# Expert rows added straight into the output tensor, with a row bound and a two-deep order of the adds

**Profile.** The page is one execution under the profiler, slowest core; times in us unless marked ns, Lnnn a source line. Parts: engine busy times, 40 slices in busy tenths (PEclk is TensorE's granted clock), DMA queues, the critical chain, the costliest instruction groups (busy, mean ns, idle before and its releaser), DMA issues.

```text
span 1639.4 us, 35877 instructions
## 1 busy us (share of the span) xinstructions
PE 1469.2 (90%) x12542; PEld 1079.9 (66%) x12542; DVE 1204.6 (73%) x3261; ACT 920.7 (56%) x2526; POOL 627.2 (38%) x761
## 2 busy tenths in 40 slices
PE   3789999999999999999999999999764599999994
PEld 2566776777777677777767777776553366666662
DVE  6478898898989889898988989898763344444442
ACT  4276766767676676767667676766631233333331
POOL 4011333424243342424334242424424355555552
PEclk8889999999999999999999999999876699999997
DMA  8201020120202022020202202010400454333334
GB/s 245 80 3 66 2 78 18 62 79 2 78 2 79 14 66 79 2 78 2 79 14 66 78 2 78 2 59 14 161 33 13 146 132 66 59 56 63 59 59 122
DMA packets 77838, 98.12 MB, mean 60 GB/s; under 512 B 20401, under 2 KB 61377, under 8 KB 77601
## 3 DMA queue, kind: packets, MB, share of 16 engines
q1 hardware_dynamic: 51152, 77.01, 14.2%
q0 software_dynamic: 15680, 18.69, 7.0%
q10 hardware_dynamic: 10832, 0.13, 0.4%
HBM read 64.89 MB, written 35.10 MB: 61 GB/s over the span
## 4 chain that ended last, share of the span: by engine, by line
PE 52%; DVE 32%; ACT 8%; issue 3%; SPq 2%; DMA 1%; POOL 1%; ACTq 0%; POOLq 0%; DVEq 0%
PE S L1298 11%; PE W L963 8%; PE W L965 7%; PE W L964 7%; DVE mx L1483 6%; PE O L1318 6%; PE T L968 5%; ACT prob L798 4%; DVE pTl L1495 3%; PE O L1067 3%; PE S L1041 2%; PE W L968 2%; DVE st_ln L1454 2%; DVE xh L1464 1%; DVE aTl L1473 1%
## 5 line engine op out<-in xcount | busy, mean ns | idle before, releaser
L798 ACT ACTIVATE prob<-S,nm 128x256 f32<-128x256 f32 x512 | 235.5, 474 | 81.4 <-DVE nm L1486 81.1
L643 POOL TENSOR_SCALAR ve_ln<-mv_ln 128x2 f32<-128x2 f32 x64 | 14.3, 223 | 572.2 <-DVE mv_ln L1457 572.1
L791 ACT ACTIVATE pTh<-T 128x512 f16<-128x512 f32 x256 | 139.5, 599 | 102.5 <-PE T L968 102.2
L1298 PE MATMUL S<-GL,xgh 128*128 x568 | 170.8, 383 | 2.7 <-DVE xgl L1786 2.7
L1483 DVE TENSOR_REDUCE mx<-S 128x2 f32<-128x512 f32 x256 | 163.2, 678 | 9.7 <-PE S L1041 9.7
L1495 DVE SCALAR_TENSOR_TENSOR pTl<-T,pTh 128x512 f16<-128x512 f32 x256 | 163.9, 681 | 6.9 <-ACT pTh L791 6.9
L729 POOL DMA_INDIRECT acc_rows<-ysb,tab x71 | 112.3, 1582 | 135.3 <-DMA acc_rows<-ysb,tab 94.5
L807 ACT ACTIVATE prob<-prob,rden 128x256 f32<-128x256 f32 x256 | 116.1, 501 | 70.8 <-DVE p0n L1504 70.8
L968 PE MATMUL T<-ident,prob 128*128 128x128 f32 x1024 | 141.2, 282 | 1.2 <-DVE prob L1510 1.1
L963 PE MATMUL W<-cTh,Wkh 128*128 128x256 f16 x512 | 140.6, 275 | 0.0
L964 PE MATMUL W<-cTl,Wkh 128*128 128x256 f16 x512 | 140.5, 274 | 0.0
(11 more groups left out here) (298 smaller groups left out, 4373.3 us busy)
## 6 DMA issues: line engine op xcount, KB each, us to landing
cx<-in_ctx_dram SPq DMA_DIRECT2D x16, 512.0 KB, 5.0
gst<-in_L_ffn_gating_w_dram SPq DMA_DIRECT2D x16, 512.0 KB, 6.1
gating_split<-gsp SPq DMA_DIRECT2D x16, 512.0 KB, 2.7
GL<-gating_split SPq DMA_DIRECT2D x8, 1024.0 KB
stg<-in_L_xattn_Wkv_dram SPq DMA_DIRECT2D x8, 512.0 KB, 13.6
xl<-in_x_dram SPq DMA_DIRECT2D x16, 256.0 KB, 3.8
lst<-in_L_ffn_linear_w_dram SPq DMA_DIRECT2D x16, 256.0 KB, 5.2
xres<-in_x_dram SPq DMA_DIRECT2D x16, 256.0 KB, 2.7
```

The source lines that it names most:

```text
L791: A(flat(pTh[:, h, :, :]), T[h][:, :], ACT.Copy).then_inc(s_pTh[h], 1)
L798: ins = A(prob[:, h, t, :], S[h][:, t * NTOK:(t + 1) * NTOK], ACT.Exp, bias=nm[:, h, t:t + 1], scale=SM, accum_out=rs[:, h, t:t + 1])
L1298: ins = M(o[:, :], (xgl if n == 2 else xgh)[i % 2][:, k, :], GLflat[:, bass.ds(w, HID)], start=(k == 0 and n == 0), stop=(k == KD - 1 and ...
```

**Old kernel.**

| | before |
|---|---|
| median of three runs | 1633.67 us |
| the profiled execution's own time | 1641.18 us |
| its span | 1639.4 us |
| TensorE busy | 1469.2 us, 90% |
| GpSimd busy | 627.2 us, 38% |
| GpSimd: the 71 adds, busy | 112.3 us, 1582 ns each |
| GpSimd: idle ahead of the adds | 135.3 us, 94.5 us of it until an earlier add landed |
| mean granted TensorE clock | 0.96 of full |

**Reference program.**

```python
_, top_k_idx = jax.lax.top_k(logits, K)                  # K = 2 of E = 8 experts, HID = 512
...
combine = jnp.einsum('blke,blk->ble', indicator, top_k_w)
gate0 = jnp.einsum('bld,ehd->bleh', x, gating_w[:, 0])
gate1 = jnp.einsum('bld,ehd->bleh', x, gating_w[:, 1])
act = jax.nn.gelu(gate0) * gate1
out = jnp.einsum('bleh,ehd,ble->bld', act, linear_w, combine)
...
x = x + jnp.tanh(g_ffn[1]) * _L1_ffn_ref(_layernorm(x, axis=-1), ...)
return x
```

**Patch.** The batches store x3 straight in the output tensor, and the adds go to the output tensor too; acc_rows, the zeroes in its extra rows and the copy at the end are gone. The adds have a row bound of 4095: places that name a row past it are left out. There are two semaphores for landed adds, one for even and one for odd tiles. An add waits for the one two tiles back; it also waits on the semaphore of the tile before it at a value out of a small table, addneed, which VectorE works out: 16 more where the tile's expert differs from that of the tile before, so that the add then waits for the last one too. GpSimd loads this value before each add from the fourth on. At the end SyncE waits for the last two adds.

```diff
@@ -175,7 +175,7 @@
             return es.enter_context(nc.semaphore(name))
 
 
-        acc_d = nc.dram_tensor("acc_rows", [ALL_ROWS, D], FP32, kind="Internal").ap()
+        out_rows = out.rearrange("b n d -> (b n) d")
         x4_d = nc.dram_tensor("x4_rows", [ALL_ROWS, D], FP32, kind="Internal").ap()
         table_d = nc.dram_tensor("routing_table", [TABLE_ROWS, 2], I32, kind="Internal").ap()
         gsplit_d = nc.dram_tensor("gating_split", [NB, P, 2 * KD * HID], FP16, kind="Internal").ap()
@@ -184,7 +184,7 @@
 
         x_v = x.rearrange("b (t p) d -> b p t d", p=P)
         ctx_v = ctx.rearrange("b (t p) d -> b p t d", p=P)
-        acc_v = acc_d[0:NTOKENS, :].rearrange("(b t p) d -> b p t d", p=P, t=TT)
+        out_v = out_rows.rearrange("(b t p) d -> b p t d", p=P, t=TT)
         x4_v = x4_d[0:NTOKENS, :].rearrange("(b t p) d -> b p t d", p=P, t=TT)
         gat_v = gating_w.rearrange("e g (k p) d -> (e g) p k d", p=P)
         lin_v = linear_w.rearrange("e (s k p) d -> (e s) p k d", p=P, k=2)
@@ -348,6 +348,9 @@
         hid = sb("hid", [P, HID])
         aH, aL = sb("aH", [P, HID], FP16), sb("aL", [P, HID], FP16)
         ysb = [sb(f"ysb{i}", [P, D]) for i in range(YS)]
+        addbase = sb("addbase", [P, N_TILES + 1])
+        newexp = sb("newexp", [P, N_TILES])
+        addneed = sb("addneed", [P, N_TILES], I32)
 
 
         def pb(name):
@@ -420,14 +423,14 @@
         s_go, s_lo = sem("gating_out"), sem("linear_out")
         s_bcur = sem("boundaries_picked")
         s_end, s_tiles = sem("batches_done"), sem("tile_steps")
-        s_we, s_add = sem("expert_weights_in"), sem("rows_added")
+        s_we, s_add = sem("expert_weights_in"), [sem("rows_added_even"), sem("rows_added_odd")]
+        s_base, s_need = sem("adds_base"), sem("adds_needed")
         s_tab = [sem(f"table_in{i}") for i in range(TB)]
         s_xg = [sem(f"rows_in{i}") for i in range(XG)]
         s_xp, s_xgh, s_xgl = sem("rows_T"), sem("rows_T_high"), sem("rows_T_low")
         s_g0, s_g1, s_gel, s_act = sem("gate0"), sem("gate1"), sem("gelu"), sem("hidden")
         s_ap, s_ah, s_al = sem("hidden_T"), sem("hidden_T_high"), sem("hidden_T_low")
         s_lin, s_yw = sem("expert_out"), sem("expert_weighted")
-        s_out = [sem("out0"), sem("out1")]
 
         block = es.enter_context(nc.Block())
 
@@ -506,7 +509,6 @@
             sp.dma_start(table_d.rearrange("(p n) c -> p (n c)", p=P),
                          fillt[:, :, :].rearrange("p n c -> p (n c)")).then_inc(s_fill, 16)
 
-            sp.dma_start(acc_d[NTOKENS:ALL_ROWS, :], zrow[:, :]).then_inc(s_x3o, 16)
             sp.dma_start(x4_d[NTOKENS:ALL_ROWS, :], zrow[:, :]).then_inc(s_x4o, 16)
             sp.wait_ge(s_init, 1)
             work = WorkBanks()
@@ -523,7 +525,7 @@
             def rows_out(i, post, work):
                 k, nfull, _ = work.at["win"][0]
                 wait_apart(sp, free[k], nfull)
-                sp.dma_start(pick(acc_v, post.n), x3[:, :, :]).then_inc(s_x3o, 16)
+                sp.dma_start(pick(out_v, post.n), x3[:, :, :]).then_inc(s_x3o, 16)
                 wait_apart(sp, s_nrm["ln4"], post.n + 1)
                 sp.dma_start(pick(x4_v, post.n), x4[:, :, :]).then_inc(s_x4o, 16)
 
@@ -564,7 +566,7 @@
 
             all_steps(sp, [work], step)
             sp.wait_ge(s_end, 1)
-            sp.wait_ge(s_x3o, 16 * (NB + 1))
+            sp.wait_ge(s_x3o, 16 * NB)
             sp.wait_ge(s_x4o, 16 * (NB + 1))
             for c in range(TT * TOPK):
                 sp.wait_ge(s_scat[c], 16 * NB)
@@ -573,12 +575,8 @@
             for e in range(early, E):
                 expert_in(e)
 
-            sp.wait_ge(s_add, 16 * N_TILES)
-            for h in range(2):
-                rows = slice(h * NTOKENS // 2, (h + 1) * NTOKENS // 2)
-                sp.dma_start(out.rearrange("b n d -> (b n) d")[rows, :], acc_d[rows, :]).then_inc(s_out[h], 16)
-            for h in range(2):
-                sp.wait_ge(s_out[h], 16)
+            for i in (N_TILES - 2, N_TILES - 1):
+                sp.wait_ge(s_add[i % 2], 16 * (i // 2 + 1))
 
 
         @block.gpsimd
@@ -711,7 +709,7 @@
 
 
             wait_apart(pool, s_x4o, 16 * (NB + 1))
-            wait_apart(pool, s_x3o, 16 * (NB + 1))
+            wait_apart(pool, s_x3o, 16 * NB)
 
             def gather(i):
                 pool.wait_ge(s_tab[i % TB], 16 * (i // TB + 1))
@@ -721,14 +719,23 @@
 
             for i in range(GATHER_AHEAD):
                 gather(i)
+            pool.iota(addbase[:, :], pattern=[[16, (N_TILES + 1) // 2], [0, 2]], base=0, channel_multiplier=0,
+                      allow_small_or_imprecise_dtypes=True).then_inc(s_base, 1)
             for i in range(N_TILES):
                 if i + GATHER_AHEAD < N_TILES:
                     gather(i + GATHER_AHEAD)
-                at_least(pool, s_add, 16 * i)
+                if i > 2:
+                    if i == 3:
+                        pool.wait_ge(s_need, 1)
+                    need = pool.value_load(addneed[0:1, i:i + 1], min_val=16, max_val=16 * N_TILES)
+                at_least(pool, s_add[i % 2], 16 * (i // 2))
                 pool.wait_ge(s_yw, i + 1)
-                pool.indirect_dma_start(out=acc_d, out_offset=bass.IndirectOffsetOnAxis(ap=tab[:, i, 0:1], axis=0),
-                                        in_=ysb[i % YS][:, :], in_offset=None, compute_op=ALU.add)\
-                    .then_inc(s_add, 16)
+                if i:
+                    pool.wait_ge(s_add[(i - 1) % 2], need if i > 2 else 16)
+                pool.indirect_dma_start(out=out_rows, out_offset=bass.IndirectOffsetOnAxis(ap=tab[:, i, 0:1], axis=0),
+                                        in_=ysb[i % YS][:, :], in_offset=None, compute_op=ALU.add,
+                                        bounds_check=NTOKENS - 1, oob_is_err=False)\
+                    .then_inc(s_add[i % 2], 16)
 
 
         @block.scalar
@@ -1563,7 +1570,7 @@
                     k, nfull, _ = work.at["win"][0]
                     dve.wait_ge(full[k], nfull)
                     dve.wait_ge(s_x2b, post.n + 1)
-                    dve.wait_ge(s_x3o, 16 * (post.n + 1))
+                    at_least(dve, s_x3o, 16 * post.n)
                     V.scalar_tensor_tensor(flat(x3[:, :, :]), W[k][:, :], tgs[:, 2:3], flat(xb[:, :, :]),
                                            ALU.mult, ALU.add).then_inc(free[k], 1)
                     dve.wait_ge(free[k], nfull)
@@ -1779,6 +1786,7 @@
             link(V.tensor_scalar(cf[:, :], cf[:, :], float(P), None, ALU.mult))
             link(V.scalar_tensor_tensor(cf[:, :], ef[:, :], float(EXPERT_ROWS), cf[:, :], ALU.mult, ALU.add))
             V.tensor_copy(row0[:, :], cf[:, :]).then_inc(s_end, 1)
+            link(V.tensor_tensor(newexp[:, 1:], ef[:, 1:], ef[:, 0:N_TILES - 1], ALU.not_equal))
 
 
             def x_low(i):
@@ -1794,12 +1802,16 @@
                 if i >= 2:
                     n = i - 2
                     dve.wait_ge(s_lin, n + 1)
-                    at_least(dve, s_add, 16 * (n - YS + 1))
+                    at_least(dve, s_add[n % 2], 16 * ((n - YS) // 2 + 1))
                     V.tensor_scalar(ysb[n % YS][:, :], Y[:, 0:D], tab[:, n, 1:2].bitcast(FP32), None, ALU.mult)\
                         .then_inc(s_yw, 1)
                 if 1 <= i <= N_TILES:
                     dve.wait_ge(s_ah, i)
                     V.scalar_tensor_tensor(aL[:, :], AP_[:, :], 1.0, aH[:, :], ALU.mult, ALU.subtract).then_inc(s_al, 1)
+                if i == 1:
+                    dve.wait_ge(s_base, 1)
+                    V.scalar_tensor_tensor(addneed[:, 1:], newexp[:, 1:], 16.0, addbase[:, 0:N_TILES - 1],
+                                           ALU.mult, ALU.add).then_inc(s_need, 1)
                 if i < N_TILES:
                     dve.wait_ge(s_g1, i + 1)
                     dve.wait_ge(s_gel, i + 1)
```

**Outcome.** Faster: a run takes 1.1% less time than it did.

The changed kernel takes 1617.12 us (median of four runs, 1615.18 to 1617.62) against 1635.43 us for the kernel before in four runs beside it: a ratio of 0.9887, 95% interval 0.9868 to 0.9906. Two of those four runs of before lay at 1637 us. The forecast was 1620.8 us with 1617.5 to 1625.5 us: the right sign, and a gain larger than the range allowed, if by a little.

A forecast was written before the change was run, and what follows sets the result against it. TensorE was taken to bound the expert stage, so the gain lay at the end: 1.8 us of wait plus 11.7 us of copy, less perhaps 0.2 us. 1633.67 less about 13 gave 1620.8 us, range 1617.5 to 1625.5 us.

The forecast's parts named there:

- The copy was put at 11.7 us: At the kernel's end, copying the whole result takes 11.7 us, from 1624.04 to 1635.7 us; the change removes it.
- 3.7 us more to the span's end: At the kernel's end, 3.7 us pass from the last transfer's landing to the span's end, before and after the change.
- the usual 3.8 us: At the kernel's end, the last add, issued at about 1618.4 us, lands 3.8 us later, at 1622.3 us.
- its wait of 1.8 us for the one before: At the end, the last add waits 1.8 us for the previous landing; this goes if both tiles share an expert.
- 1.8 us less 0.2 us: At the end, 1.8 us gained from the last add's wait, less perhaps 0.2 us for slower issue with the bound.
- The sum of about 13 us: Whole gain, at the kernel's end: 1.8 us of wait plus 11.7 us of copy, 13.5 us, less perhaps 0.2 us.
- TensorE was said never to wait for the landed adds: In the expert stage TensorE is busy all 100.00 us, so letting an add overtake the previous landing brings nothing.
- The strongest way to the other side: Longer add issue, say by 2.5 us, makes GpSimd pace the 71 tiles: about 1656 us; slower had chance 0.04.
- GpSimd's free 2 us: In the expert stage GpSimd works 2.55 us of each 4.55 us tile, leaving 2 us free.
- The flag and the value load: In the expert stage, VectorE's flag arithmetic and GpSimd's value load are hidden, as GpSimd has 2 us free per tile.

**Why the prediction missed, point by point.**

The main cause of the measured outcome is the end of the kernel without its copy. Put back alone in the changed kernel, the copy of 4 MB from the internal tensor to the output costs 11.6 to 12.2 us (1628.75 us against 1617.12 and 1616.54 us), of the 16.2 us between the kernels on one chip. The rest of the end is the shorter way of the last add: from the start of the last weighted tile (ysb) to the landing of the last add 4.04 us instead of 6.06 us. Some 1.9 us more lie in the expert stage. Times of the kernel before are those of its second profile, unless the first is named.

- **The copy was put at 11.7 us, with 3.7 us more to the span's end, which stay.** The net of 11.7 us came out right by luck, as both terms were wrong. The 11.7 us are the median of two landings, 9.2 and 14.3 us in the first profile; the copy is over with the longer one, in the second profile 14.8 us after the first issue, and only 0.5 us then follow. Without the copy the end is not 0.5 but 3.7 us behind the last landing: GpSimd's DRAIN of 6.43 us, the instruction at the end of its program, was hidden under the copy before and now ends last. So 14.8 us went and 3.2 us came back, 11.6 us net; that the new tail has the 3.7 us of the forecast is chance. The Trainium skill, DMA: Bandwidth & Descriptors, Anatomy of one DMA — SWDGE (gpsimd) path, fits a DMA by 2.0 us plus its bytes over 436 GB/s; worked out for the 4.19 MB, an estimate from that page is 11.6 us. The page's fit is for DMAs issued by GpSimd, and the measured 14.8 us of these two from SyncE, between two places in DRAM, decide.
- **The last add was to land in the usual 3.8 us, and its wait of 1.8 us for the one before to go.** The last two tiles hold only table places past the last expert's rows. With the bound all their rows are dropped and they land in 2.7 us, 1.0 us sooner. Of the time between the weighted tile and the last add (1.80 us in the first profile of before, 1.92 us in the second) only about 1.1 us were the wait for a landing. The other 0.8 us pass in any case, and the prediction had them at nothing: 0.79 us in the kernel before where the tile alone held the add (1297.52 to 1298.31 us), 0.88 us in the middle of the changed kernel (1501.37 to 1502.25 us), and 0.83 us at its end (1608.24 to 1609.07 us). The wait itself is gone, as the last two tiles are of one expert. The profile names the landing before as what the last add waited for, but GpSimd's wait ended at 1608.28 us and that landing was complete only at 1608.35 us. Shorter landing and shorter wait together gave 2.0 us, where 1.8 us less 0.2 us had been put down. The shorter landing counts in this sum only because the copy is subtracted behind it: in the changed kernel the last landing comes 3.5 us ahead of the DRAIN's end, so 1.0 us more of it would not have made the kernel longer. The tile and its add, in the kernel before and in the middle of the changed one:

```profile
1297.04 0.48 DVE L1798 TENSOR_SCALAR ysb<-O,tab 128x256 f32<-128x256 f32 x1 [0.20 <-PE O L1318]
1298.31 1.59 POOL L729 DMA_INDIRECT acc_rows<-ysb,tab  x1 [2.13 <-DVE ysb L1798]
```

```profile
1500.89 0.48 DVE L1806 TENSOR_SCALAR ysb<-O,tab 128x256 f32<-128x256 f32 x1 [0.20 <-PE O L1325]
1502.25 1.58 POOL L735 DMA_INDIRECT out_dram<-ysb,tab  x1 [1.68 <-DVE ysb L1806]
```

- **The sum of about 13 us is the step that failed: the end was put too low, and the expert stage at no gain.** The whole end gave 13.6 us: 21.37 us from the last ysb to the span's end before, 7.74 us after. In the expert stage, from its first gating matmul to the last ysb, the kernel before took 329.07 us (328.23 us in its first profile), the changed one 327.18 and 327.00 us. Of the 1.9 us between 329.07 and 327.18 us, 0.66 us are one late gather: TensorE waits 0.42 us for it, until 1318.67 us, and the five tiles around it take 23.43 us instead of 22.77 us. The first profile of before has no such wait. The other 1.25 us are the clock. After TensorE had stood idle for 17.5 us (before) and 16.2 us (after), its first matmuls ran at the lower granted clock. The engines in two stretches, the kernel before first (columns: us, PE, PEld, DVE, ACT and POOL busy; then granted clock, DMA share, GB/s):

```profile
1280.00:1285.00 5.00, 4.54 (x12) 2.01 (x13) 0.60 (x2) 1.89 (x3) 1.05 (x2) 0.50 0.57 163
1285.00:1290.00 5.00, 5.00 (x24) 2.53 (x23) 2.01 (x4) 1.36 (x3) 0.00 (x0) 0.85 0.71 221
```

```profile
1280.00:1285.00 5.00, 4.42 (x14) 2.10 (x15) 0.75 (x2) 1.97 (x3) 1.70 (x3) 0.60 0.60 168
1285.00:1290.00 5.00, 5.00 (x30) 2.85 (x28) 2.55 (x5) 1.53 (x4) 0.00 (x0) 1.00 0.77 231
```

  A mean of 0.85 puts the step from 1.2 to 2.4 GHz at 1286.5 us, and one of 0.60 at 1284.0 us: about 6.0 us after the first gating matmul in the kernel before (5.6 us in its first profile) and 3.5 us in the changed one (3.1 us in its second). Half rate for 2.5 us more costs some 1.3 us, by estimate; the first ysb of the kernel before starts 1.25 us later in the stage. The three profiled kernels without a row bound had 5.6 to 6.0 us there, the five with one 2.7 to 4.0 us. Whether that is the bound's doing or chance was not tried. End and stage make 15.5 us of the 16.2 us. The rest is not explained, and is less than what executions differ by: the expert stage began at 1280.58 and at 1278.96 us in the two profiles of the changed kernel. The base differs as well: the kernel before has medians of 1633.67, 1635.43, 1633.07 and 1632.73 us in its sets of runs.
- **TensorE was said never to wait for the landed adds, so that letting an add overtake brings nothing.** This was true of the kernel before and was shown: the new order alone leaves it at 1633.32 us against 1632.73 us (ratio 1.0006, 0.9996 to 1.0015). It is false inside the change. With the strict order put back in the changed kernel the time is 1638.04 us, 21 us more. Most of this is the row bound. The bound alone makes the kernel before 11 us slower, 1644.26 us, though an add's issue stays at 1.58 us. It puts a MOVE between GpSimd's waits and each add, and from a landing to the start of the next add pass 0.79 us instead of 0.24 us. In a strict chain that adds to 3.8 us or more of landing, and the adds come every 4.75 us where TensorE needs 4.55 us per tile. The strict order put back in the changed kernel has a separate wait as well, with 0.90 us from landing to add and an add every 4.82 us; over 70 intervals the 0.07 us more are some 5 us of the 21 us, by estimate. Late adds make late gathers, and TensorE is busy 97.5 us of 100. The order lets landing and next issue overlap, and the bound's price disappears.
- **The strongest way to the other side was a bound that makes each issue longer by more than GpSimd's free 2 us.** The right suspect in the wrong account. GpSimd's free time was never short (53.48 us busy of 100 with the bound alone). The issue stayed at 1.58 us, and the price of 0.55 us fell on the serial chain landing, next add, landing, whose slack was the 4.55 us of a tile less some 4.1 us.
- **The flag and the value load** cost nothing that shows in the expert stage: TensorE is busy 100.00 us of 100 there.

The Trainium skill, Perfetto Trace Analysis, Identifying Dependency Chains, says that an instruction which waits for several engines may have EventSemaphore instructions put ahead of it. This case's trace agrees, and adds a price: with the new order alone the separate wait sits ahead of each add, and 0.75 us pass from the landing to the add's start.

Why two adds may be in flight at all only within one expert is a matter of shared rows: the Trainium skill, DMA: Bandwidth & Descriptors, Rules for kernel authors, says that an accumulating DMA reads its destination and writes it later with nothing to hold the bytes in between, so that another add landing there is lost. No run here shows such a loss, since every kernel kept the waits between tiles that can share a row.

The overlap did one thing and the missing copy another, and the change needed both: with the bound in and the copy gone but the order strict, the kernel took 1638.04 us, 5 us more than the kernel before (1633.07 us beside it).

**What to carry to other kernels.**

When a chain of DMAs waits for each other, set its period against the period of the engine that paces the stage: landing plus what lies between landing and next issue, and not the issuing engine's busy share. A feature that seems free by busy time (a bound, a register move, one more semaphore) is paid once per link of such a chain. And when a last transfer is taken away, look at what else was still running under it, here a DRAIN of 6.4 us on GpSimd, and take the longest of its parts for its length, not their median.

**What the runs showed of the hardware.**

- An indirect DMA that adds, issued by GpSimd, starts 0.24 us after the landing it waits for when that wait sits on the DMA itself, 0.75 us after it when a separate wait stands ahead, 0.79 us with a register MOVE ahead, and mostly 0.90 us with both.
- The same DMA lands mostly 3.7 to 3.8 us after its start with 128 rows of 1 KB (3.6 to 6.5 us in the second profile of before), and in 2.7 us when the bound drops all rows; at the kernel's end the issue is 1.55 us in both.
- GpSimd's DRAIN at the end takes 6.42 to 6.43 us in every run where it was read, against 0.5 to 0.6 us on VectorE and ScalarE. It begins 0.2 us ahead of the last indirect DMA's busy time, and it ended 2.5 us after that DMA's landing before and 3.5 us after it in the changed kernel.
